# Row maxima of a causal attention: the mask added by VectorE inside the maximum, with a new order of the steps around it

## The chip, the core and the metric

The kernel runs on one core of a Trainium2 chip. The metric is the device time of one execution in microseconds (us); lower is better. Engines are named as in the profile: PE (TensorE, matmuls) with PEld (its weight loads), DVE (VectorE), ACT (ScalarE), POOL (GpSimd) and SP (which issues the transfers).

## The reference, cut to what matters

A decoder of two layers over 16 sequences of 256 tokens, 128 wide. Each layer has a self attention, a cross attention and a feed-forward part, each followed by a residual and a layer norm. The change touches the self attention of layer 1: 16 heads of 64, with a causal mask that is added.

```
scores = jnp.einsum('bqhi,bkhi->bhqk', Q, K) / jnp.sqrt(jnp.float32(HEAD_SIZE))
mask = jnp.triu(jnp.full((S, S), -10000.0, dtype=scores.dtype), k=1)
scores = scores + mask
probs = jax.nn.softmax(scores, axis=-1)
vals = jnp.einsum('bkhi,bhqk->bqhi', V, probs)
```

The kernel takes the row maximum of each head from scores in bf16 (queries in partitions), and computes the scores a second time, transposed and in fp32, for the exponentials. Only the first of the two, the maxima, is changed.

## The kernel before

The program has three parts. Part one does layer 0's attentions and the router, part two the experts, part three everything of layer 1. Part three is a loop of eight iterations over pairs of sequences, 0 and 1. Its work is cut into steps, written here with the sequence first: S(1,4) is step S number 4 of sequence 1. The steps that matter:

- For layer 1's self attention (L1): K, Q and V are projections; C casts Q and K to bf16 (two halves); S(s,0) to S(s,7) each compute the scores of two heads and reduce them to row maxima in `peak_w`; N turns the eight steps' maxima into a shift; T(s,g,k) computes transposed scores with shift and mask, which ACT exponentiates; P multiplies by the values; D, B, W and L divide, project and normalise.
- For the cross attention (L1X) and the feed-forward attention (L1F) the letters mean the same, with smaller shapes; XT is a transpose of the tokens, A1 and A2 transposes of L1F's output.

In an S step of L1, PE fills two banks of PSUM (a unit): four score matmuls (L704) and four mask matmuls (L711), which accumulate a causal mask that is held in bf16 (`masks`). DVE then takes the maxima of both banks in one reduction (L1281), 128 partitions by 1024 elements to four columns, and frees the unit.

Each engine runs its instructions in the order in which the steps stand in one list. The list is woven from six streams by a table, `TURNS3`: streams A and B are the main steps of sequences 0 and 1, C and D the early steps of the next pair (K, half of Q, S 4 to 7), E and F the values V. Each S, T and B step takes the next of two units of the ring "Q", in the order of the list (the two units of a T step of L1F are both); a step that fills a unit waits until the step that filled it last has been drained by DVE or ACT. Where PE changes the shape of its tiles between matmuls, `tilings` lists the shapes of a step, and `turned` picks which part comes first so that fewer changes are needed.

Of the kernel before, what the change touches and what calls it, by code (L numbers as in the profile page):

```python
# [6 lines left out]
BF16 = mybir.dt.bfloat16  # L7
# [109 lines left out]
def phase3_streams():  # L117
# [8 lines left out]

TURNS1 = ("A B D A C G B A2 B A C B G D B C B A2 D2 C D2 B A C D G C B D C2 B D G A B C D B E D B A D E D C D A "
          "G B F B F E G F A2 E B A2 E F A F2 G F B A2 B A F B A B A C B3 C G A C2 F")
TURNS3 = ("B3 A3 B D2 A D A D A B D F A D A F B A B A B D A C D3 B C F A C B D A F A B3 C D A E A E B E C B3 D "
          "A2 B2 A2 C B2 D C A C A C B C B2 C B A B A B A B E A B A D A C B2 A2 B A B A2 B2 A2 B A B A B C A B "  # L130
          "A B2 A2 B A3 C B C A B4 A B3 A B A B2 A B A B2 A B A4 B A3")
AHEAD1, AHEAD3 = (22, 17, 6, 0, 0, 0, 0), (16, 23, 15, 15, 4, 4)


# [44 lines left out]
def tilings(step):  # L179

    kind, a = step[0], step[1]
    narrow = not isinstance(a, Attn) or not a.big
    if kind in ("C", "CK", "D", "L", "RN", "RL", "Z", "Y"):
        return ()
    if kind in ("S", "T") and a in (L0, L1):
        return ((32, 128), (32, 32)) if narrow else ((64, 128), (64, 64))
    if kind in ("S", "T") and a is L1X:
        return ((128, 128),)
    if kind == "T" or kind == "S" and a is L1F:
        return ((32, 128),)  # L190
    if kind == "P":
        return {L1: ((128, 64), (128, 32)), L0X: ((128, 64),)}.get(a, ((128, 32),))
    if kind == "N" and narrow:
        return ((128, 32),)
    if kind == "R3":
        return ((64, 64),)
    if kind in ("R2", "VW") or (kind, a) == ("W", L1F):
        return ((128, 64),)
    return ((128, 128),)
# [37 lines left out]
def decoder_program(nc, inp, out):  # L237
    ctx = ExitStack()
    with ctx:
# [43 lines left out]
        gate_w = w_early[:, 512:576]  # L283
        gate_b = w_early[:, 576:640]
        sel_m = w_early[:, 0:256].bitcast(BF16).rearrange("p (g k) -> p g k", g=4)
        masks = w_early[:, 256:640].bitcast(BF16).rearrange("p (u c) -> p u c", u=2)
        b0_o = sb("b0_o", [128, 128])
        bx_o = sb("bx_o", [128, 128])

# [328 lines left out]
        def tensor_step(pe, v, step):  # L618
# [63 lines left out]
            elif kind == "S":  # L682
# [12 lines left out]
                if turned:  # L695
                    carry_wait(pe)
                if a is L1:
                    for part in (1, 0) if turned else (0, 1):
                        if part == 0:

                            for n, q0 in enumerate((128, 0)):
                                for u in range(2):
                                    r = rows64(u)
                                    last = mm(banks[:, u, 256 * n:256 * n + 256], qb[s][r, which, q0:q0 + 128],  # L704
                                              kb[s][r, which, :], start=(n == 0 and not turned), stop=(n == 1 and turned),
                                              skip_group_check=True)
                        else:
                            for u in range(2):
                                for w in range(2):
                                    r, o = rows64(w ^ u), rows64(w)  # L710
                                    last = mm(banks[o, u, 128:512], ident_add[r, r], masks[r, u, :],  # L711
                                              start=turned, stop=not turned, skip_group_check=True)
                elif a is L1X:
                    for t in range(2):
                        last = mm(banks[:, t, :], xb[s][:, 128 * t:128 * t + 128], a_xb[s][:, 512 * which:512 * which + 512],
# [505 lines left out]
        def vector_step(dve, v, step):  # L1221
# [37 lines left out]
            elif kind == "S":  # L1259
                which, banks, pk = S_STEPS[a][step[3]], v.pair(step), peak_of[a][s]  # L1260
                dve.wait_ge(*v.filled(step))
                if a is L1:
                    dst = peak_w[s][:, :, which % 2, which // 2:which // 2 + 65:64].rearrange("p n u -> p u n")
                    src = banks.rearrange("p u (n k) -> p u n k", n=2)
                elif a is L1X:
                    dst, src = peak_w[s][:, :, 0, 8 * which:8 * which + 8], banks.rearrange("p t (h k) -> p t h k", h=8)
                elif a is L0X:
                    dst, src = pk[:, :, 0:8], banks.rearrange("p t (h k) -> p t h k", h=8)
                else:
                    jp, part = which  # L1270
                    if a is L1F:
                        dst = pk[:, part, 4 * jp:4 * jp + 4].rearrange("p (j i) -> p j i", j=2)
                        src = banks.rearrange("p j (i k) -> p j i k", i=2)
                    elif part == "low":
                        dst = pk[:, 0, 8 * jp:8 * jp + 8].rearrange("p (j i) -> p j i", j=2)
                        src = banks.rearrange("p j (i k) -> p j i k", i=4)
                    else:
                        i0 = 0 if part == "high0" else 2
                        dst = pk[:, 1, 8 * jp:8 * jp + 8].rearrange("p (j i) -> p j i", j=2)[:, :, i0:i0 + 2]
                        src = banks.rearrange("p j (i k) -> p j i k", i=2)  # L1280
# [717 lines left out]
        def _(dve):  # L1998
# [52 lines left out]
            experts_vector(dve)  # L2051
            for s in AB:
                ms(shift_big[s], 0.0)
            for u in range(2):
                cp(masks[:, u, 0:256].rearrange("p (n k) -> p n k", n=2),
                   tri_s[:, 2 * u, :].unsqueeze(1).to_broadcast([128, 2, 128]))
            ms(masks[:, :, 256:384], -250.0)
            for r in range(0, 128, 32):
                rows = slice(r, r + 32)
                if r % 64 == 0:  # L2060
# [97 lines left out]
```

## Time and profile before

| | us |
|---|---|
| median of three runs | 1883.22 |
| lowest and highest | 1882.91, 1889.95 |
| the profiled execution | 1889.21 |
| its span, first to last instruction | 1887.4 |
| PE busy | 1628.9 (86%) |
| DVE busy | 1112.3 (59%) |
| ACT busy | 824.0 (44%) |

The profile is of one execution. The profiled one lies 6 us above the median, so a sum made against it is carried over to the median as a difference. Part three fills the span from about 720 us on; in its middle one iteration takes 141 us, of which PE is busy for 131 and DVE for 85.

### The profile page before, as it was taken

Reading aid. Unit: us, or ns where it says so; the run is one execution under the profiler, and the core shown is the slowest. Engines: PE = TensorE matmul, PEld = TensorE weight load, DVE = VectorE, ACT = ScalarE, POOL = GpSimd, SP = SyncE. Lnnn points to the kernel's source line nnn. Section 1 sums busy time; section 2 is a strip of 40 time slices with the busy share of each in tenths; the row PEclk is TensorE's granted clock in tenths of the full one; section 3 lists DMA queues with packets and bytes.
Section 4 is the critical chain, followed back from the end, with each engine's and each line's share of the span. In section 5 each row is a group of like instructions: output and inputs, shape, how many; then the busy total and the mean of one; then the engine's idle time right before and its main releaser. Section 6 shows DMA issues by size and latency. Waiting matters only on the chain.

```text
span 1887.4 us, 41666 instructions
## 1 busy us (share of the span) xinstructions
PE 1628.9 (86%) x17584; PEld 1061.5 (56%) x17616; DVE 1112.3 (59%) x2248; ACT 824.0 (44%) x1515; POOL 235.2 (12%) x392
## 2 busy tenths in 40 slices
PE   3899988999873767998998998998998998998985
PEld 1555555555542654665665665665665665665663
DVE  6187777777561345377376377376376376376353
ACT  1555665556520113435435435435435435435422
POOL 0011110111015330011011011011011011011011
PEclk9999999999876888999999999999999999999997
DMA  8421111111158241010011011011011011001000
GB/s 271 158 85 63 50 58 51 56 63 44 45 149 68 73 133 39 2 55 31 7 48 38 7 40 45 7 40 46 7 37 49 7 36 50 7 2 47 5 1 6
DMA packets 64810, 95.70 MB, mean 51 GB/s; under 512 B 9240, under 2 KB 47106, under 8 KB 63892
## 3 DMA queue, kind: packets, MB, share of 16 engines
q1 hardware_dynamic: 61491, 89.20, 14.3%
q0 software_dynamic: 2560, 3.46, 2.3%
q8 instruction: 142, 2.33, 0.5%
q10 hardware_dynamic: 576, 0.39, 0.1%
q14 instruction: 41, 0.33, 0.1%
HBM read 56.02 MB, written 38.80 MB: 50 GB/s over the span
## 4 chain that ended last, share of the span: by engine, by line
PE 55%; DVE 24%; ACT 7%; issue 6%; POOL 4%; another core or an unknown queue 3%; DMA 1%; DVEq 0%; ACTq 0%; SPq 0%; POOLq 0%; PEldq 0%
PE psum L990 7%; DVE peak L1281 5%; PE psum L804 5%; PE psum L898 5%; PE psum L647 3%; ACT prob L1158 3%; PE psum L662 3%; PE psum L885 3%; PE psum L672 3%; PE psum L856 2%; DVE w_shared L1281 2%; PE psum L813 2%; PE psum L799 2%; POOL rstd L1456 2%
## 5 line engine op out<-in xcount | busy, mean ns | idle before, releaser
L1158 ACT ACTIVATE prob<-psum 128x1024 f32<-128x1024 f32 (+1 forms) x352 | 322.7, 945 | 351.4 <-PE psum L793 107.5
L1281 DVE TENSOR_REDUCE w_shared<-psum 128x4 bf16<-128x1024 f32 (+1 forms) x160 | 194.2, 1223 | 190.1 <-PE psum L711 125.7
L1281 DVE TENSOR_REDUCE peak<-psum 128x4 bf16<-128x1024 f32 (+1 forms) x160 | 190.7, 1217 | 17.9 <-PE psum L736 11.8
L1453 POOL TENSOR_TENSOR rstd<-moments,eps 128x2 f32<-128x2 f32 x64 | 15.4, 240 | 1016.3 <-DVE moments L1203 1016.3
L804 PE MATMUL psum<-qt,kt 64*128 64x256 f32 x1024 | 131.4, 376 | 0.0
L898 PE MATMUL psum<-prob,v_big 128*64 128x256 f32 x1024 | 124.6, 385 | 0.2 <-issue 0.2
L804 PEld LDWEIGHTS psum<-qt,kt 64*128 64x128 f32 x1024 | 98.5, 189 | 10.8
L898 PEld LDWEIGHTS psum<-prob,v_big 128*64 128x64 f32 x1024 | 68.0, 136 | 43.0 <-issue 11.9
L939 PE MATMUL psum<-prob,va 128*32 128x256 f32 (+1 forms) x1536 | 88.1, 356 | 0.3 <-ACT prob L1158 0.2
L1309 DVE TENSOR_TENSOR qt<-qt,psum 128x1024 f32<-128x1024 f32 x32 | 38.3, 1217 | 84.7 <-PE psum L966 84.7
L1102 ACT ACTIVATE kt<-psum,b_qk 128x256 f32<-128x256 f32 x128 | 53.7, 470 | 51.2 <-PE psum L662 50.8
L1165 ACT COPY qt<-psum 128x512 f32<-128x512 f32 x64 | 37.6, 587 | 85.9 <-PE psum L898 85.9
L647 PE MATMUL psum<-xt,w_late 128*128 128x256 f32 x256 | 74.4, 429 | 0.6
L662 PE MATMUL psum<-xt,w_late 128*128 128x256 f32 x256 | 68.3, 396 | 5.9 <-ACT xt L1080 3.0
L1089 ACT ACTIVATE qt<-psum,b_qk 128x256 f32<-128x256 f32 x128 | 53.8, 473 | 37.6 <-PE psum L647 36.9
L672 PE MATMUL psum<-w_late,xt 128*128 128x512 f32 x128 | 67.7, 612 | 2.0 <-PEq L1059 1.2
L885 PE MATMUL psum<-prob,ones_g 128*32 128x128 f32 x2048 | 67.5, 275 | 0.0
L990 PE MATMUL psum<-w_late,prob 128*128 128x128 f32 x512 | 65.6, 286 | 0.8
L990 PEld LDWEIGHTS psum<-w_late,prob 128*128 128x128 f32 x512 | 61.4, 198 | 7.2 <-issue 6.9
L885 PEld LDWEIGHTS psum<-prob,ones_g 128*32 128x32 f32 x2048 | 52.5, 109 | 21.5 <-issue 21.5
L851 PE MATMUL psum<-shift_n,sel_h 32*128 32x384 bf16 (+1 forms) x384 | 38.5, 388 | 28.6 <-ACT prob L1158 16.7
L939 PEld LDWEIGHTS psum<-prob,va 128*32 128x32 f32 x1536 | 42.2, 111 | 35.2 <-issue 13.3
(327 smaller groups left out, 3248.6 us busy)
## 6 DMA issues: line engine op xcount, KB each, us to landing
zd<-kx SPq DMA_DIRECT2D x24, 512.0 KB, 5.7
union<-zd SPq DMA_DIRECT2D x16, 768.0 KB, 4.3
w_late<-ad SPq DMA_DIRECT2D x16, 512.0 KB, 3.7
w_late<-vd SPq DMA_DIRECT2D x16, 512.0 KB, 4.6
ad<-union SPq DMA_DIRECT2D x16, 256.0 KB, 2.2
vd<-union SPq DMA_DIRECT2D x16, 256.0 KB, 2.3
xg<-union SPq DMA_DIRECT2D x16, 192.0 KB, 2.0
w_late<-in_w1T SPq DMA_DIRECT2D x1, 2816.0 KB
```

What stands on the lines that cost most here:

```text
L647: last = mm(bank[:, j * 256:(j + 1) * 256], w[:, c * 128:(c + 1) * 128], x, start=True, stop=True)
L662: last = mm(bank[:, j * 256:(j + 1) * 256], w1_qkv[:, c * 128:(c + 1) * 128], xt[s][:, :], start=True, stop=True)
L672: last = mm(bank[:, :], xt[s][:, t * 128:(t + 1) * 128], w1_qkv[:, 2048 + 512 * half:2560 + 512 * half], start=True, stop=True)
L804: last = mm(banks[:, u, j * 256:(j + 1) * 256], kt[s][r, c, ktile * 128:(ktile + 1) * 128], qt[s][r, c, :], start=False, stop=turned, skip ...
L885: last = mm(sums[r:r + 32, 0:128], ones_g[:, u, g, :], prob[s][:, slot + 2 * k + u, c:c + 128], start=(g == 0 and k == 0 and u == 0), stop ...
L898: last = mm(bank[64 * u:64 * u + 64, j * 256:(j + 1) * 256], v_big[s][:, k, h * 64:(h + 1) * 64], prob[s][:, slot + 2 * k + u, j * 256:(j ...
L939: last = mm(bank[32 * j:32 * j + 32, c + q0:c + 256], lhs, p, start=(g == 0 and k == 0), stop=(k == 1), skip_group_check=True)
L990: last = mm(bank[:, t * 128:(t + 1) * 128], heads, w[:, u, :], start=(u == 0 and t == 0), stop=(u == 7), skip_group_check=True)
L1089: last = nc.scalar.activation(qt[s][:, c, :], bank[:, j * 256:(j + 1) * 256], ACT.Identity, bias=bias)
L1102: last = nc.scalar.activation(kt[s][:, c, :], bank[:, j * 256:(j + 1) * 256], ACT.Identity, bias=b1_qk[:, 8 + c:9 + c])
L1158: nc.scalar.activation(prob_of[a][s][:, slot + 2 * i:slot + 2 * i + 2, 0:n], v.pair(step, i)[:, :, 0:n], ACT.Exp, scale=a.scale).then_inc( ...
L1281: nc.vector.tensor_reduce(dst, src, axis=AX.X, op=ALU.max).then_inc(v.free(step), 1)
```

## The change

PE computes the bare scores. DVE adds the mask and takes the maximum in one operation, which takes one head and one half of the queries at a time: four operations of 128 by 256 in place of one reduction of 128 by 1024. The mask is now in fp32 in SBUF (`score_mask`), read as the second operand, and the sum is written back over the scores in PSUM. `TURNS3` has a new order.

```diff
-    if kind in ("S", "T") and a in (L0, L1):
+    if kind == "S" and a is L1:
+        return ((64, 128),)
+    if kind in ("S", "T") and a in (L0, L1):
...
-TURNS3 = ("B3 A3 B D2 A D A D A B D F A D A F B A B A B D A C D3 B C F A C B D A F A B3 C D A E A E B E C B3 D "
+TURNS3 = ("B4 D A3 D A D2 A B F A F A2 D F D B2 A3 B2 D2 C D A C B C F A D A C B2 A D C B E D A C B2 C D B2 E D "
...
-                    for part in (1, 0) if turned else (0, 1):
-                        if part == 0:
-                            for n, q0 in enumerate((128, 0)):
-                                for u in range(2):
-                                    r = rows64(u)
-                                    last = mm(banks[:, u, 256 * n:256 * n + 256], qb[s][r, which, q0:q0 + 128],
-                                              kb[s][r, which, :], start=(n == 0 and not turned), stop=(n == 1 and turned),
-                                              skip_group_check=True)
-                        else:
-                            for u in range(2):
-                                for w in range(2):
-                                    r, o = rows64(w ^ u), rows64(w)
-                                    last = mm(banks[o, u, 128:512], ident_add[r, r], masks[r, u, :],
-                                              start=turned, stop=not turned, skip_group_check=True)
+                    for n, q0 in enumerate((128, 0)):
+                        for u in range(2):
+                            r = rows64(u)
+                            last = mm(banks[:, u, 256 * n:256 * n + 256], qb[s][r, which, q0:q0 + 128], kb[s][r, which, :],
+                                      start=True, stop=True)
...
-                    dst = peak_w[s][:, :, which % 2, which // 2:which // 2 + 65:64].rearrange("p n u -> p u n")
-                    src = banks.rearrange("p u (n k) -> p u n k", n=2)
+                    for u in range(2):
+                        for n in range(2):
+                            scores, col = banks[:, u, 256 * n:256 * n + 256], which // 2 + 64 * u
+                            last = nc.vector.tensor_tensor_reduce(scores, scores, score_mask[:, 128 * n:128 * n + 256], 1.0, -BIG,
+                                                                  ALU.add, ALU.max, peak_w[s][:, n, which % 2, col:col + 1])
+                    last.then_inc(v.free(step), 1)
+                    return
...
-            for u in range(2):
-                cp(masks[:, u, 0:256].rearrange("p (n k) -> p n k", n=2),
-                   tri_s[:, 2 * u, :].unsqueeze(1).to_broadcast([128, 2, 128]))
-            ms(masks[:, :, 256:384], -250.0)
+            ms(score_mask[:, 0:128], 0.0)
+            ts(score_mask[:, 128:256], tri_s[:, 0, :], 320.0, None, ALU.mult)
+            ms(score_mask[:, 256:384], -80000.0)
```

How this stands in the built program, first on DVE. Before, between the end of L1F of sequence 1 (the layer norm of `summed1`) and the first S step of the next pair's sequence 1, each row with `w_shared` being one S step or two:

```order
L1281 TENSOR_REDUCE peak0<-psum 128x4 x3
L1324 TENSOR_TENSOR summed1<-psum,x_res1 128x256
L1198 BN_STATS stats1<-summed1 128x6 x2
L1203 BN_AGGR moments1<-stats1 128x2 x2
L1217 TENSOR_SCALAR x_out1<-summed1,moments1,rstd1 128x128 x2
L1229 CAST kb1<-kt1 128x1024
L1281 TENSOR_REDUCE w_shared<-psum 128x2x2 x2
L1316 RECIPROCAL rec0<-psum 128x16
```

The same place on DVE after the change, from the same reduction to the cast:

```order
L1278 TENSOR_REDUCE peak0<-psum 128x4 x3
L1321 TENSOR_TENSOR summed1<-psum,x_res1 128x256
L1190 BN_STATS stats1<-summed1 128x6 x2
L1195 BN_AGGR moments1<-stats1 128x2 x2
L1258 ISA psum,w_shared<-psum,w_early 128x256
L1258 ISA w_shared 128x1
L1258 ISA psum,w_shared<-psum,w_early 128x256
L1258 ISA w_shared 128x1
L1258 ISA psum,w_shared<-psum,w_early 128x256
L1258 ISA w_shared 128x1
L1209 TENSOR_SCALAR x_out1<-summed1,moments1,rstd1 128x128 x2
L1221 CAST kb1<-kt1 128x1024
```

(One of the step's four pairs of rows, which reads as the three shown, is left out.) One S step is now eight instructions: four over 128x256, each followed by one that writes a single column. The step is S(0,5); it has moved from behind the cast to between the sums and the output of L1F's layer norm.

On PE, before, from the output projection of L1F in sequence 1 (L980, `vx1`) to the first S step of sequence 1 (`kb1`):

```order
L980 MATMUL psum<-wf_o,vx1 64x128 x4
L770 MATMUL psum<-neg_ident,peak0 32x128 x8
L851 MATMUL psum<-shift_n0,sel_h 128x512 x4
L856 MATMUL psum<-qt0,kx 128x256 x8
L647 MATMUL psum<-xt1,w_late 128x256 x2
L851 MATMUL psum<-shift_n0,sel_h 128x512 x4
L856 MATMUL psum<-qt0,kx 128x256 x8
L647 MATMUL psum<-xt1,w_late 128x256 x2
L939 MATMUL psum<-prob0,va0 32x256 x8
L704 MATMUL psum<-kb0,qb0 128x256 x4
L711 MATMUL psum<-w_early,ident_add 64x384 x4
L939 MATMUL psum<-prob0,va0 32x256 x8
```

After the change, from the same projection (now L972) on:

```order
L972 MATMUL psum<-wf_o,vx1 64x128 x4
L703 MATMUL psum<-kb0,qb0 128x256 x4
L762 MATMUL psum<-neg_ident,peak0 32x128 x8
L649 MATMUL psum<-xt1,w_late 128x256 x2
L843 MATMUL psum<-shift_n0,sel_h 128x512 x4
L848 MATMUL psum<-qt0,kx 128x256 x8
L649 MATMUL psum<-xt1,w_late 128x256 x2
L843 MATMUL psum<-shift_n0,sel_h 128x512 x4
L848 MATMUL psum<-qt0,kx 128x256 x8
L674 MATMUL psum<-w_late,xt0 128x512
L931 MATMUL psum<-prob0,va0 32x256 x8
L703 MATMUL psum<-kb0,qb0 128x256 x4
```

S(0,5) (L703) now stands ahead of L1F's T steps (L843 with L848), both projections Q of sequence 1 (L649) ahead of the second T step, and V(0,3) (L674) has come in behind it; S(0,6), which stood later, follows the first P step (L931). No mask matmul stands behind an S step.

On PE, before, where L1F of sequence 1 begins: the transpose of its tokens (L631, `x_norm1`), the projection Q of L1F (L647, `xt_nested1`) and what stands between them:

```order
L912 MATMUL psum<-prob0,ones_x 32x128 x8
L631 MATMUL psum<-ident,x_norm1 128x128 x2
L912 MATMUL psum<-prob0,ones_x 32x128 x8
L662 MATMUL psum<-xt0,w_late 128x256 x2
L647 MATMUL psum<-xt_nested1,w0_qkv 128x256 x2
```

The same place after the change (transpose L633, projection L649):

```order
L904 MATMUL psum<-prob0,ones_x 32x128 x8
L633 MATMUL psum<-ident,x_norm1 128x128 x2
L904 MATMUL psum<-prob0,ones_x 32x128 x8
L649 MATMUL psum<-xt_nested1,w0_qkv 128x256 x2
L664 MATMUL psum<-xt0,w_late 128x256 x2
```

A projection K of sequence 0 (L662, now L664) stood between the two and now stands behind them.

## Rows read from the trace of the kernel before

**Rows 1.** The page: part 4, chain by engine; part 5, the V projections.

```profile
PE 55%; DVE 24%; ACT 7%; issue 6%; POOL 4%; another core or an unknown queue 3%; DMA 1%; DVEq 0%; ACTq 0%; SPq 0%; POOLq 0%; PEldq 0%
...
L672 PE MATMUL psum<-w_late,xt 128*128 128x512 f32 x128 | 67.7, 612 | 2.0 <-PEq L1059 1.2
```

**Rows 2.** Busy time by stretch; behind POOL: granted clock, DMA share, GB/s.

```profile
1153.27:1184.88 31.61, 25.72 (x262) 14.24 (x264) 21.94 (x36) 16.08 (x27) 3.48 (x7) 0.95 0.07 18
1184.88:1294.40 109.52, 105.51 (x1076) 73.12 (x1078) 64.07 (x111) 47.12 (x78) 10.19 (x21) 1.00 0.10 35
1160.00:1164.50 4.50, 2.03 (x22) 0.93 (x22) 4.43 (x7) 0.50 (x2) 0.00 (x0) 1.00 0.00 0
1164.50:1169.00 4.50, 3.96 (x24) 2.49 (x24) 2.10 (x7) 2.09 (x4) 1.60 (x3) 0.62 0.13 34
```

**Rows 3.** Timeline of PE around one S step: start, length (us).

```profile
1053.68 0.39 PE L704 MATMUL psum<-kb,qb 64*128 64x256 bf16 x4
1054.00 0.36 PE L711 MATMUL psum<-w_early,ident_add 64*64 64x384 bf16 x4
1054.29 1.95 PE L898 MATMUL psum<-prob,v_big 128*64 128x256 f32 x16
```

**Rows 4.** Groups of DVE instructions by form, the whole span.

```profile
L1281 DVE TENSOR_REDUCE w_shared<-psum 128x4 bf16<-128x1024 f32 x128 | 155.1, 1224 | 180.0 <-PE psum L711 125.7 <-PE psum L704 54.1
...
L1324 DVE TENSOR_TENSOR summed<-psum,x_res 128x256 f32<-128x256 f32 x64 | 26.9, 421 | 56.6 <-PE psum L990 48.5 <-PE psum L997 4.8 <-PE psum L980 1.7
...
L1203 DVE BATCH_NORM_AGGREGATE moments<-stats 128x2 f32<-128x6 f32 x128 | 15.9, 165 | 9.6 <-DVE stats L1198 0.5
...
L1376 DVE MEMSET qt<- 128x4 f32 x16 | 1.0, 62 | 2.9 <-DVE qt L1373 2.9
```

**Rows 5.** Timeline, 1153 to 1186 us: L1F, then the maxima of sequence 1.

```profile
1155.06 1.23 DVE L1281 TENSOR_REDUCE w_shared<-psum 128x4 bf16<-128x1024 f32 x1 [2.53 <-PE psum L711]
...
1163.89 0.41 DVE L1324 TENSOR_TENSOR summed<-psum,x_res 128x256 f32<-128x256 f32 x1
...
1164.80 0.61 PE L851 MATMUL psum<-shift_n,sel_h 32*128 32x512 bf16 x4 [0.48 <-ACT shift_n L1146]
...
1166.38 0.93 DVE L1217 TENSOR_SCALAR x_out<-summed,moments,rstd 128x128 f32<-128x128 f32 x2 [1.17 <-POOL rstd L1456]
...
1169.24 0.40 PE L851 MATMUL psum<-shift_n,sel_h 32*128 32x512 bf16 x4 [0.48 <-ACT prob L1158]
...
1170.53 1.94 ACT L1158 ACTIVATE prob<-psum 128x1024 f32<-128x1024 f32 x2 [0.70 <-PE psum L856]
...
1172.35 0.85 ACT L1089 ACTIVATE qt<-psum,b_qk 128x256 f32<-128x256 f32 x2
...
1173.22 1.23 DVE L1281 TENSOR_REDUCE w_shared<-psum 128x4 bf16<-128x1024 f32 x1 [5.31 <-PE psum L711]
1173.23 1.04 ACT L1119 CAST qb<-qt 128x1024 bf16<-128x1024 f32 x1
...
1175.06 1.23 DVE L1281 TENSOR_REDUCE w_shared<-psum 128x4 bf16<-128x1024 f32 x1 [0.61 <-PE psum L711]
...
1176.83 2.35 DVE L1281 TENSOR_REDUCE w_shared<-psum 128x4 bf16<-128x1024 f32 x2
...
1180.34 1.20 DVE L1281 TENSOR_REDUCE w_shared<-psum 128x4 bf16<-128x1024 f32 x1
...
1182.44 2.35 DVE L1281 TENSOR_REDUCE w_shared<-psum 128x4 bf16<-128x1024 f32 x2
...
1184.88 0.10 PEld L799 LDWEIGHTS psum<-shift,w_early 64*128 64x128 bf16 x2
```

**Rows 6.** Timeline: a wait on an S step, and L1F's tokens before their projection.

```profile
1059.19 0.10 PEld L799 LDWEIGHTS psum<-shift,w_early 64*128 64x128 bf16 x2 [0.44 <-DVE w_shared L1281]
...
1134.15 1.27 ACT L1075 ACTIVATE xt_nested<-psum,bf_cols 128x64 f32<-128x64 f32 x4 [0.40 <-PE psum L631]
...
1135.47 0.74 PEld L647 LDWEIGHTS psum<-xt_nested,w_qkv 128*128 128x128 f32 x4
```

More of the change, by code:

```diff
@@ L128 @@
           "G B F B F E G F A2 E B A2 E F A F2 G F B A2 B A F B A B A C B3 C G A C2 F")
-TURNS3 = ("B3 A3 B D2 A D A D A B D F A D A F B A B A B D A C D3 B C F A C B D A F A B3 C D A E A E B E C B3 D "
-          "A2 B2 A2 C B2 D C A C A C B C B2 C B A B A B A B E A B A D A C B2 A2 B A B A2 B2 A2 B A B A B C A B "
-          "A B2 A2 B A3 C B C A B4 A B3 A B A B2 A B A B2 A B A4 B A3")
+TURNS3 = ("B4 D A3 D A D2 A B F A F A2 D F D B2 A3 B2 D2 C D A C B C F A D A C B2 A D C B E D A C B2 C D B2 E D "
+          "B A2 B A B C A B A2 C3 B3 A B2 A B2 A E A B A D B A C B A B A4 B2 C B A B A B2 A E A C A B A B2 A B "
+          "A3 C B A B A B3 A B A B2 A B3 A B A B A2 B A5 B2 A")
 AHEAD1, AHEAD3 = (22, 17, 6, 0, 0, 0, 0), (16, 23, 15, 15, 4, 4)
@@ L285, in decoder_program @@
         sel_m = w_early[:, 0:256].bitcast(BF16).rearrange("p (g k) -> p g k", g=4)
-        masks = w_early[:, 256:640].bitcast(BF16).rearrange("p (u c) -> p u c", u=2)
+        score_mask = w_early[:, 256:640]
         b0_o = sb("b0_o", [128, 128])
```

## The prediction

> **What bounds the kernel.** I read the chain of work that ended last first: PE holds 55% of it and DVE 24% [rows 1]. An average of that kind hides the stages, so next came busy time by stretch. I cut one iteration of part three in two. From 1184.88 to 1294.40 us PE is busy for 105.5 of 109.5 us: PE sets the time there, and a matmul less is time won. From 1153.27 to 1184.88, where L1F runs and the maxima of sequence 1 are taken, PE is busy for 25.7 of 31.6 us, and DVE for 21.9 [rows 2]. The timeline of that stretch shows why: PE waits for reductions, and from 1175.06 on DVE works almost without a gap, six S steps with A1, the layer norm sums and the output between them, until T(1,0,1) starts at 1184.88, when the last of the six has drained its unit [rows 5]. So the change takes work from PE, which sets 109 us of an iteration, and gives work to DVE, which sets much of the other 32.
>
> **What is removed.** In an S step the score matmuls start at 1053.68, the mask matmuls at 1054.00, the next step at 1054.29 [rows 3]: the mask costs PE 0.29 us from start to start, the change of tile shape included. I take 0.3. There are 16 S steps in an iteration. In the new order seven of them lie where PE sets the time: S(0,0) to S(0,3) among the T steps, S(1,4) to S(1,6) among the projections. That wins 7 x 0.3 = 2.1 us. The other nine lie in the stretch that DVE sets; there a shorter S step on PE only makes PE wait longer.
>
> **What an S step costs on DVE.** Before, 1.224 us; two in a row take 2.35, so one starts about 0.1 before the last has ended [rows 4, 5]. After, four operations over 128x256, each followed by an instruction that writes one column. No row shows this operation. The nearest row for the large half, PSUM and SBUF in, 128x256 in fp32, takes 0.421. For the small half the nearest is a memset of four columns, with no input as here, 0.062; a statistic of two columns takes 0.165 [rows 4]. Without any overlap the step is 4 x (0.421 + 0.062) = 1.93 us. If every large one starts 0.1 early, as the reductions do, it is about 1.6. I take 1.8, nearer to the upper value because each small instruction needs the end of the large one. The bounds: 1.2, no dearer than the reduction, and 4 x (0.421 + 0.165) = 2.34.
>
> The fixed part can be read off: 1.224 us for 1024 columns and 0.421 for 256 leave 1.05 ns a column and about 0.15 us for each instruction [rows 4], so eight instructions in place of one pay it again and again. The Trainium skill, VectorE: DVE Perf Modes, in the section on the TRN2 errata, speaks against such a change: a fixed latency is paid by each instruction, so many small tiles pay it for each tile. By its formula for a PSUM source an operation over 256 columns takes 120 + 256 cycles at 0.96 GHz, an estimate of 0.39 us, with which the step would be 1.82 us and the sum below would not change by more than 2 us; the trace's 0.421 is near it.
>
> **What this does to the stretch that DVE sets**, with 1.8 for the step, times as in [rows 5]. (a) L1F of sequence 0: S(1,7) and S(0,4) stand ahead of its maxima on DVE, which begin with the S step at 1155.06. They add 2 x (1.8 - 1.22) and give back 0.3 at the start, so L1F's layer norm sums for sequence 1 move from 1163.89 to about 1164.75. (b) S(0,5) now stands behind these sums. L1F's first T step of sequence 0 takes both units of the ring, one of which S(0,5) has, so it waits for it: 1164.75 + 1.2 for the sums (from 1179.18, where the pair of S steps ends, to 1180.34) + 1.8 = 1167.8, against 1164.80 before. (c) From that T step to the maxima of sequence 1: fill 1.3 (1169.24 to 1170.53), exponential 1.94, then on ACT a projection 0.85 and the cast 1.04, which the new order puts ahead of the second exponential, and half of that one until a unit is free: PE can fill S(0,6) at about 1173.9 and DVE starts it at about 1174.5. S(1,0) follows at 1176.3, against 1175.06. The 5.31 us for which DVE waited ahead of S(0,5) stay. (d) From S(1,0) to T(1,0,1): five S steps now (S(1,0) to S(1,3), then S(0,7)), 9.0, with A1 0.55, the sums 1.2, POOL's answer 1.17, which S(1,3) covered before and nothing covers now, and the output 0.9. That is 12.8, so T(1,0,1) starts at 1189.15 in place of 1184.88, 4.3 later. V(0,3) has been moved into this stretch from the one that PE sets; 67.7 us over 64 such steps are 1.06 each [rows 1]. Net loss 3.25 us an iteration. Nine S steps are on this path, so 0.1 us on the step is 0.9 us here.
>
> **What else moves.** T(1,2,1) stands one T step behind S(0,1), on its unit. In such a place PE waited 0.44 us before [rows 6]; with 1.8 for 1.23 it waits 0.57 more. L1F's first projection of sequence 1 reads tokens that ACT writes from 1134.15 for 1.27 us; it started at 1135.47 because K(0,1) filled the time [rows 6]. K now stands behind it, only sums of about 0.45 us remain, and 0.85 us lie bare. The setup of the mask (three small instructions for three) lies under part two's wait for the experts. No transfer changes, and none stands behind an S step on SP's or POOL's queue.
>
> **The sum.** An iteration: -2.1 + 3.25 + 0.57 + 0.85 = +2.6 us. The S steps run eight times, so +20 us. The profiled execution took 1889.2, 6 above the median; carried over, 1883.2 + 20 = 1903 us. Ten S steps count in all, so 0.1 us on the step is 8 us: 1.65 gives about 1891, 1.93 about 1914. No loss is left at about 1.55.
>
> **The rivals.** First, faster: the pair of instructions runs into itself on DVE, the small one under the tail of the large one, and a large one at little more than its columns, 256 x 1.05 ns = 0.27. Then a step takes about 1.2 to 1.4 us and the seven masks win: 20 - 80 x (0.4 to 0.6) gives 1871 to 1855. It decides from a step of 1.43 downward, which is where the 0.5% begins that I take as what a measurement of this kernel can tell from no change. For it speaks the 0.1 of overlap between reductions; against it that the small one reads the result of the large one. Second, the loss is eaten: PE's work in the stretch that DVE sets (V(0,3), the two projections Q) was moved there by the new order, and my sum gives it only V(0,3); with one or two us more of such work, or a step near 1.6, it ends between 1874 and 1892. Third, dearer: the small instruction costs what the statistic does, 2.34 for the step, 1946; or the clock. From 1160 to 1164.5, where PE was busy for 2.03 of 4.5 us, the granted clock was 1.00, and in the next 4.5 us it was 0.62 [rows 2], a mean of the full 2.4 GHz and of 1.2. With DVE slower, PE is emptier still between 1176 and 1189, and the T steps behind it could run at 1.2 GHz: 1 to 1.5 us an iteration, 1911 to 1915 with the rest as summed. The Trainium skill, TensorE: Matmul & The Clock Gate, says in its part on the clock gate that the engine's default is the low clock and that activity releases it; the fall after 1164.5 agrees.
>
> **Chances.** Dearer step as summed (1.65 to 2.0, up to about 1920): 0.46. Much dearer or the clock, above that: 0.12. Loss eaten: 0.20. Faster: 0.22. So faster by over 0.5% 0.22, within it 0.20, slower 0.58. The likeliest case's own range is 1891 to 1920. The range for all, with about a tenth left out on each side, is 1864 to 1934.
>
> **What would show it.** In the new profile: a large operation of 0.40 to 0.43 us and a small one near 0.06, 16 x 8 pairs of four; PE's L711 group gone and its 0.3 us in each S step; T(1,0,1) about 4 us later behind L1F than before; DVE busy for about 94 us of an iteration, not 85; more of the chain on DVE; an iteration of about 143.5 us. I am wrong if a step takes 1.4 us or less, if PE's stretch shrinks by more than 2 us an iteration, or if L1F's first T step doesn't wait for S(0,5).

## The result, and the profile after

The changed kernel takes 1897.2 us (median of 32 runs; 1888.6 to 1903.4), the kernel before 1885.4 (32 runs). The ratio is 1.0055, 95% interval 1.0044 to 1.0067: slower by about 10 us. The forecast was 1903 us, slower, with 1864 to 1934 as its range. The direction held, the loss is half of the one forecast, and the runs below show that it is not made up as the working had it.

The chain of work that ended last, after; it answers to [rows 1]:

```profile
PE 49%; DVE 30%; issue 6%; ACT 6%; POOL 4%; another core or an unknown queue 3%; DMA 1%; DVEq 0%; ACTq 0%; SPq 0%; POOLq 0%; PEldq 0%
```

PE has lost six points of the chain and DVE has gained as many. The groups of the changed step, by form (behind the count: busy us, mean ns; then idle time ahead), answer to the L1281 row of [rows 4]:

```profile
L1258 DVE CUSTOM_DVE_ANT_0 psum<-psum,w_early 128x256 f32<-128x256 f32 x512 | 201.0, 458 | 116.8 <-PE psum L703 116.6 <-issue 0.2
L1258 DVE DVE_READ_ACCUMULATOR2_ANT w_shared<- 128x1 bf16 x512 | 73.0, 143 | 0.0
```

By these means a step would be 4 x (0.458 + 0.143) = 2.40 us. The timeline of DVE (start, length) shows that it isn't, since the rows overlap. Two S steps in a row, then the end of the run:

```profile
1175.88 0.43 DVE L1258 CUSTOM_DVE_ANT_0 psum<-psum,w_early 128x256 f32<-128x256 f32 x1 [0.64 <-PE psum L703]
1176.23 0.14 DVE L1258 DVE_READ_ACCUMULATOR2_ANT w_shared<- 128x1 bf16 x1
1176.23 0.47 DVE L1258 CUSTOM_DVE_ANT_0 psum<-psum,w_early 128x256 f32<-128x256 f32 x1
1176.62 0.14 DVE L1258 DVE_READ_ACCUMULATOR2_ANT w_shared<- 128x1 bf16 x1
1176.62 0.47 DVE L1258 CUSTOM_DVE_ANT_0 psum<-psum,w_early 128x256 f32<-128x256 f32 x1
...
1177.38 0.47 DVE L1258 CUSTOM_DVE_ANT_0 psum<-psum,w_early 128x256 f32<-128x256 f32 x1
...
1184.11 0.42 DVE L1321 TENSOR_TENSOR summed<-psum,x_res 128x256 f32<-128x256 f32 x1
...
1186.62 0.93 DVE L1209 TENSOR_SCALAR x_out<-summed,moments,rstd 128x128 f32<-128x128 f32 x2 [1.17 <-POOL rstd L1453]
1187.47 0.42 DVE L1258 CUSTOM_DVE_ANT_0 psum<-psum,w_early 128x256 f32<-128x256 f32 x1
```

Each instruction that reads the accumulator starts together with the next large operation, and the large ones start 0.384 us apart (eight of them in the 3.07 us ahead of 1184.11). So a step takes 1.54 us from start to start, against 1.15 before (a pair of reductions in 2.35, the second of them 1.20 [rows 5]).

To see where an iteration gains and loses I cut it in four. I runs from L1F's first projection of sequence 1 to that of sequence 0, II to the shift matmuls of T(1,0,1) (its mask, 0.23 us, stands behind them before the change and ahead of them after), III to T(0,3,1), the last T step of layer 1, and IV to the next iteration. Busy time by stretch (PE, PEld, DVE, ACT, POOL; then granted clock, DMA share, GB/s), first the kernel before, one iteration, I to IV:

```profile
1419.38:1437.06 17.68, 16.08 (x133) 11.13 (x132) 14.20 (x27) 10.63 (x23) 2.89 (x7) 1.00 0.17 60
1437.06:1468.79 31.73, 25.73 (x262) 14.17 (x264) 22.14 (x36) 16.09 (x27) 3.47 (x7) 0.95 0.06 18
1468.79:1512.92 44.13, 44.06 (x566) 28.98 (x563) 11.97 (x19) 19.01 (x22) 0.00 (x1) 1.00 0.01 2
1512.92:1561.03 48.11, 45.59 (x385) 32.95 (x384) 37.68 (x66) 18.07 (x35) 7.83 (x16) 1.00 0.17 56
```

After, the same iteration, and stretch II of two others:

```profile
1424.52:1441.00 16.48, 14.98 (x120) 10.50 (x120) 13.42 (x26) 8.83 (x19) 3.00 (x7) 1.00 0.18 64
1441.00:1476.06 35.06, 27.19 (x232) 14.14 (x232) 25.96 (x100) 16.23 (x28) 3.47 (x7) 0.85 0.05 13
1476.06:1518.96 42.90, 42.38 (x548) 28.68 (x544) 13.50 (x47) 18.72 (x22) 0.00 (x0) 1.00 0.02 5
1518.96:1567.77 48.81, 45.75 (x382) 32.84 (x381) 38.33 (x87) 19.12 (x39) 7.74 (x16) 1.00 0.17 55
...
1154.92:1189.48 34.56, 26.76 (x233) 14.12 (x234) 25.96 (x100) 16.23 (x28) 3.47 (x7) 0.90 0.05 13
...
1010.30:1046.72 36.42, 28.91 (x232) 15.24 (x232) 25.97 (x100) 16.01 (x28) 3.47 (x7) 0.81 0.05 13
```

Stretch II is 3.1 us longer (its median before is 31.92, over five iterations), I and III are 1.2 shorter each, IV is 0.7 longer: +1.4 us an iteration in the middle of the loop. Eight times that is 11 us; in the two profiles the last iteration, with no pair behind it, is 1.6 us shorter after the change. The rows of stretch II also hang on the clock: the same steps take 34.56 us in the iteration whose mean granted clock is 0.90, 35.06 at 0.85 and 36.42 at 0.81.

### The profile page after: what moved, and what is told of

It is laid out like the page before. It is cut to its first block, busy times and chain, and to the rows that moved or that the text cites. A ratio compares the mean times of both kernels' runs of the same rounds, so it can differ in the third digit from the quotient of the medians.

```text
span 1894.9 us, 41530 instructions
## 1 busy us (share of the span) xinstructions
PE 1610.6 (85%) x17072; PEld 1052.3 (56%) x17104; DVE 1154.4 (61%) x3144; ACT 816.4 (43%) x1515; POOL 234.8 (12%) x392
## 4 chain that ended last, share of the span: by engine, by line
PE 49%; DVE 30%; issue 6%; ACT 6%; POOL 4%; another core or an unknown queue 3%; DMA 1%; DVEq 0%; ACTq 0%; SPq 0%; POOLq 0%; PEldq 0%
PE psum L982 6%; DVE peak L1278 5%; DVE psum L1258 5%; PE psum L890 5%; PE psum L796 4%; ACT prob L1150 3%; PE psum L805 3%; PE psum L877 3%; PE psum L649 3%; PE psum L674 3%; PE psum L664 2%; PE psum L848 2%; POOL rstd L1453 2%; PE psum L791 2%
## 5 line engine op out<-in xcount | busy, mean ns | idle before, releaser
L1258 DVE CUSTOM_DVE_ANT_0 psum<-psum,w_early 128x256 f32<-128x256 f32 x512 | 201.0, 458 | 116.8 <-PE psum L703 116.6
L931 PE MATMUL psum<-prob,va 128*32 128x256 f32 (+1 forms) x1536 | 89.6, 356 | 0.5 <-ACT prob L1150 0.4
L649 PE MATMUL psum<-xt,w_late 128*128 128x256 f32 x256 | 84.1, 465 | 1.1 <-ACT qt L1081 0.3
L1244 DVE TENSOR_TENSOR v_big<-psum,w_late 128x512 f32<-128x512 f32 x64 | 43.9, 685 | 48.8 <-PE psum L674 47.8
L674 PE MATMUL psum<-w_late,xt 128*128 128x512 f32 x128 | 68.7, 629 | 5.2 <-ACT xt L1072 3.0
L1258 DVE DVE_READ_ACCUMULATOR2_ANT w_shared<- 128x1 bf16 x512 | 73.0, 143 | 0.0
L703 PE MATMUL psum<-kb,qb 64*128 64x256 bf16 x512 | 53.5, 291 | 17.9 <-DVE w_shared L1258 14.7
L664 PE MATMUL psum<-xt,w_late 128*128 128x256 f32 x256 | 67.0, 390 | 0.9 <-ACT xt L1072 0.6
L649 PEld LDWEIGHTS psum<-xt,w_late 128*128 128x128 f32 x256 | 53.8, 228 | 20.2 <-issue 7.0
```

Of the source, the lines that this page charges most:

```text
L649: last = mm(bank[:, j * 256:(j + 1) * 256], w[:, c * 128:(c + 1) * 128], x, start=True, stop=True)
L664: last = mm(bank[:, j * 256:(j + 1) * 256], w1_qkv[:, c * 128:(c + 1) * 128], xt[s][:, :], start=True, stop=True)
L674: last = mm(bank[:, :], xt[s][:, t * 128:(t + 1) * 128], w1_qkv[:, 2048 + 512 * half:2560 + 512 * half], start=True, stop=True)
L931: last = mm(bank[32 * j:32 * j + 32, c + q0:c + 256], lhs, p, start=(g == 0 and k == 0), stop=(k == 1), skip_group_check=True)
L1258: last = nc.vector.tensor_tensor_reduce(scores, scores, score_mask[:, 128 * n:128 * n + 256], 1.0, -BIG, ALU.add, ALU.max, peak_w[s][:, n, ...
```

## The experiments

Theory A, from the prediction, with the step's price as just read: the maxima on DVE cost (1.54 - 1.15) on about ten steps of an iteration, the masks win PE 2.1 us, and the order is about neutral. Theory B: the new order makes the loss. All kernels were timed in five rounds beside the kernel before. "Before" is its median in the same rounds; I to IV are medians of five iterations, read as in the windows above (us).

| kernel | us (runs) | before | ratio (95%) | I | II | III | IV |
|---|---|---|---|---|---|---|---|
| before | 1885.4 (32) | | | 17.69 | 31.92 | 44.13 | 48.10 |
| changed | 1897.2 (32) | 1885.4 | 1.0055 (1.0044-1.0067) | 16.49 | 35.06 | 42.90 | 48.81 |
| e1 order alone | 1892.1 (12) | 1887.3 | 1.0039 (1.0018-1.0060) | 16.55 | 33.77 | 43.53 | 49.51 |
| e2 operation alone | 1897.6 (6) | 1887.3 | 1.0076 (1.0047-1.0105) | 18.10 | 33.87 | 43.09 | 48.33 |
| e3 no mask, new order | 1871.3 (11) | 1887.3 | 0.9925 (0.9902-0.9948) | 16.55 | 32.29 | 42.49 | 48.65 |
| e4 no mask, old order | 1867.6 (6) | 1887.3 | 0.9912 (0.9884-0.9941) | 17.69 | 31.40 | 42.68 | 48.03 |
| e5 128 keys, new order | 1871.3 (11) | 1881.8 | 0.9939 (0.9921-0.9956) | 16.54 | 32.26 | 42.42 | 48.48 |
| e6 128 keys, PE masks | 1870.7 (8) | 1881.8 | 0.9937 (0.9916-0.9958) | 17.59 | 30.83 | 43.59 | 48.00 |
| e7 K ahead | 1895.2 (6) | 1881.8 | 1.0064 (1.0040-1.0087) | 16.23 | 35.06 | 42.90 | 49.12 |
| e8 V back | 1905.2 (6) | 1881.8 | 1.0120 (1.0094-1.0145) | 17.67 | 34.92 | 42.90 | 48.83 |
| e9 S back | 1909.9 (5) | 1885.6 | 1.0138 (1.0115-1.0160) | 16.49 | 37.15 | 43.36 | 48.82 |
| e10 mixture, new order | 1867.6 (6) | 1885.6 | 0.9904 (0.9884-0.9925) | 16.55 | 32.20 | 42.42 | 48.49 |
| e11 mixture, old order, V moved | 1885.7 (12) | 1885.6 | 1.0001 (0.9985-1.0017) | 17.84 | 32.07 | 42.93 | 48.08 |
| e12 mixture, old order | 1867.0 (6) | 1883.0 | 0.9922 (0.9908-0.9936) | 17.84 | 31.20 | 42.93 | 48.06 |

**e1 and e2: the two halves of the change.** e1 is the kernel before with the new `TURNS3`, e2 the changed kernel with the old one.

```diff
 # e1, on the kernel before; e2 the reverse on the changed kernel
-TURNS3 = ("B3 A3 B D2 A D A D A B D F A D A F B A B A B D A C D3 B C F A C B D A F A B3 C D A E A E B E C B3 D "
+TURNS3 = ("B4 D A3 D A D2 A B F A F A2 D F D B2 A3 B2 D2 C D A C B C F A D A C B2 A D C B E D A C B2 C D B2 E D "
```

> The kernel before with nothing changed but the order of part three, which is the new one; the masks stay on TensorE and the maxima on one reduction. Theory A (the price of the maxima on VectorE makes the loss: 1.54 us a step from start to start in place of 1.15, on ten steps of an iteration, against seven masks of 0.3 us won): the change's +1.4 us an iteration is +1.8 of operation and about -0.4 of order, so this kernel is within 0.5% of before, 1878 to 1888 us. Theory B (the new order makes the loss, the operation is about free): 1894 to 1900 us, as the changed kernel.

> The changed kernel with the old order of part three: the operation alone. Theory A: +1.8 us an iteration, 1895 to 1903 us. Theory B: 1880 to 1888 us, no different from before.

Neither theory holds alone. The operation in the old order costs 0.76%, as A said. But the order alone costs 0.39% where A had it neutral, and with both the loss is 0.55%, less than the sum. Eight times the 1.5 us by which e1's median iteration is longer would be 12 us; 0.39% is 7. In its profile two early iterations and the next to last are no longer than before, and the last one is 3.6 us shorter.

**e3 and e4: no mask at all.** The S steps of layer 1 add no mask, so their maxima are those of all 256 keys; the T steps mask as ever.

```diff
                 if a is L1:
-                    for u in range(2):
-                        for n in range(2):
...
+                    dst = peak_w[s][:, :, which % 2, which // 2:which // 2 + 65:64].rearrange("p n u -> p u n")
+                    src = banks.rearrange("p u (n k) -> p u n k", n=2)
```

> The changed kernel with the mask left out altogether: VectorE takes the maxima of the bare scores with the one reduction of the kernel before, in the new order. The output is then not exactly the reference's softmax shift; the time shows what the dear step costs. Theory A: ten steps of an iteration become 0.39 us shorter, 31 us in all, about 1866 us (1858 to 1875). Theory B: the order holds the time, 1888 to 1898 us.

> The kernel before with the mask left out altogether (no mask matmuls, one reduction of the bare scores), in the old order: what TensorE's masks are worth. Theory A: 2.1 us an iteration, some 17 us, 1864 to 1872 us. Theory B puts no number on this one; if it stays within 0.5% of before, then the masks cost TensorE nothing and the change had nothing to win.

Both as A said, within its ranges. The stretches of e1, e3 and the changed kernel split the change, since each differs from the one before by one thing. From e1 to e3 PE loses its masks: II -1.48, III -1.04, IV -0.86, in all -3.38. From e3 to the changed kernel DVE's step goes from 1.15 to 1.54: II +2.77, III +0.41, IV +0.16, I -0.06, in all +3.28, or 8.4 steps of 0.39. From before to e1 the order: +1.52.

The two rows of stretch II, first e1, then e3:

```profile
1438.62:1472.39 33.77, 28.45 (x270) 14.64 (x271) 23.03 (x37) 16.12 (x28) 3.48 (x7) 0.90 0.05 13
```

```profile
1422.32:1454.61 32.29, 25.80 (x232) 13.52 (x234) 23.03 (x37) 16.24 (x28) 3.48 (x7) 0.89 0.05 13
```

DVE's work is the same 23.03 us in both, and yet the stretch that DVE was said to set is 1.48 us shorter once PE has no masks.

The order's share hangs on the clock. Below is stretch II of e1 in an earlier iteration, with PE's timeline there: the last maxima of L1F (L748), L1F's output projection (L980), Q(1,0) (L647) and L1F's first T step (L851); then the same four rows of the iteration above:

```profile
1009.69:1042.27 32.58, 27.26 (x268) 14.25 (x269) 22.93 (x37) 16.13 (x28) 3.49 (x7) 0.95 0.05 14
...
1017.92 0.39 PE L748 MATMUL psum<-kb,qb 32*128 32x512 bf16 x2 [1.74 <-DVE peak L1281]
...
1019.14 0.66 PE L980 MATMUL psum<-wf_o,vx 128*64 128x128 f32 x8 [0.46 <-ACT vx L1172]
...
1020.67 2.08 PE L647 MATMUL psum<-xt,w_late 128*128 128x256 f32 x4
1022.68 0.61 PE L851 MATMUL psum<-shift_n,sel_h 32*128 32x512 bf16 x4
```

```profile
1446.84 0.51 PE L748 MATMUL psum<-kb,qb 32*128 32x512 bf16 x2 [1.74 <-DVE peak L1281]
...
1448.43 1.12 PE L980 MATMUL psum<-wf_o,vx 128*64 128x128 f32 x8 [0.46 <-ACT vx L1172]
...
1450.82 2.08 PE L647 MATMUL psum<-xt,w_late 128*128 128x256 f32 x4
1452.83 0.61 PE L851 MATMUL psum<-shift_n,sel_h 32*128 32x512 bf16 x4
```

Both iterations run alike until 8.2 us behind L1F's projection, where PE has just waited 1.74 us for DVE (L748). Then the granted clock falls to 0.5 in the later one, while in the earlier one it stays at 1.00 for some 2 us more, and the T step starts 14.21 us after L1F's projection in place of 12.99. Stretch II takes 33.77 us in the five iterations of e1 at 0.90, and 32.58 and 32.50 in the two at 0.95; the kernel before takes 31.82 and 31.73 in its two at 0.95. So at 0.95 the order adds about 0.8 us to stretch II (0.23 of it the mask that has moved in from III), and 1.2 us more come where the clock falls earlier. The changed kernel has no iteration at 0.95. Its 35.06 is at 0.85, where e3's 32.29 is at 0.89, so the +2.77 holds the 0.50 read above; at a like clock the step's price is some 2.8 us an iteration, seven steps of 0.39.

**e5 and e6: fewer columns.** Queries 0 to 127 can see keys 0 to 127 alone, so the other half of their scores need be neither computed nor reduced. e5 does this in the changed kernel, e6 in the kernel before, with two reductions for one; in both the score matmuls (not shown) shrink with the columns.

```diff
 # e5
...
-                            scores, col = banks[:, u, 256 * n:256 * n + 256], which // 2 + 64 * u
+                            scores, col = banks[:, u, 256 * n:256 + 128 * n], which // 2 + 64 * u
...
 # e6
...
-                                    last = mm(banks[o, u, 128:512], ident_add[r, r], masks[r, u, :],
+                                    last = mm(banks[o, u, 128:384], ident_add[r, r], masks[r, u, 0:256],
...
```

> The changed kernel, new order, but the half of the queries that may see only the first 128 keys takes its scores and its maximum over these 128 alone (the other 128 are masked anyhow, so the maxima are the same). Theory A (an operation costs some 1.05 ns a column and the step's price counts on about eight steps of an iteration): two of four operations fall from 0.384 to about 0.25 us from start to start, the step from 1.54 to 1.27, 18 us in all, 1875 to 1882 us. Rival (the price is that of the pair of instructions, not of its columns): the short operation still takes 0.35, the step 1.47, 1890 to 1896 us.

> The kernel before, old order, masks on TensorE, with the same cut: 128 keys for that half, a mask matmul of 256 columns in place of 384, and two reductions of 512 and 256 in place of one of 1024. Theory A: the step on VectorE falls from 1.15 to about 0.95 us (13 us in all), and TensorE saves about 0.1 us a step where it sets the time (6 to 9 us): 1864 to 1873 us. Rival (a second reduction's fixed part eats the columns saved): 1878 to 1886 us.

One step of e5 in the timeline of DVE:

```profile
1175.93 0.33 DVE L1258 CUSTOM_DVE_ANT_0 psum<-psum,w_early 128x128 f32<-128x128 f32 x1
1176.18 0.14 DVE L1258 DVE_READ_ACCUMULATOR2_ANT w_shared<- 128x1 bf16 x1
1176.18 0.46 DVE L1258 CUSTOM_DVE_ANT_0 psum<-psum,w_early 128x256 f32<-128x256 f32 x1
```

The short operation lets the next start after 0.25 us, as A said: the price goes by columns, 1.04 ns each, plus about 0.12. e5 is still faster than A's range (II -2.80 us from the changed kernel, where eight steps of 0.27 are 2.2). Its clock is part of that: four of its five iterations are at 0.95, and the one at 0.85, the changed kernel's, takes 33.35 us, 1.71 less than there. e6 falls into A's. Both beat the kernel before.

**e7 to e9: single steps of the order put back.** In the list of steps:

```diff
 # e7
+('K', L1, 0, 3)
 ('Q', L1F, 1, 0)
-('K', L1, 0, 3)
 # e8
+('V', L1, 0, 3)
 ('XT', L1F, 0, 0)
...
-('V', L1, 0, 3)
 # e9
-('S', L1, 0, 5)
...
 ('T', L1F, 0, 0, 0)
...
 ('P', L1F, 0, 0)
+('S', L1, 0, 5)
...
-('S', L1, 0, 6)
...
 ('Q', L1, 0, 0)
+('S', L1, 0, 6)
```

> The changed kernel with one step moved in its order: layer 1's last K projection of sequence 0 goes back ahead of L1F's first Q projection, so that it fills the time in which the tokens of that projection are written. Theory A (0.7 to 0.85 us lie bare there in each iteration): 6 us less, 1889 to 1893 us. Rival (the wait there is only moved to the next step): 1895 to 1899 us.

The rival: 1.0064 against 1.0055 for the changed kernel. The timeline of PE, changed kernel, then e7:

```profile
1424.52 1.13 PE L649 MATMUL psum<-xt_nested,w_qkv 128*128 128x256 f32 x4 [0.59 <-ACT xt_nested L1067]
1425.49 1.03 PE L664 MATMUL psum<-xt,w_late 128*128 128x256 f32 x4
1426.66 1.05 PE L958 MATMUL psum<-rdiag,spread_b 128*128 128x256 bf16 x8
```

```profile
1424.08 1.03 PE L649 MATMUL psum<-xt_nested,w_qkv 128*128 128x256 f32 x4
1425.92 1.05 PE L958 MATMUL psum<-rdiag,spread_b 128*128 128x256 bf16 x8 [0.81 <-DVE rdiag L1296]
```

The wait of 0.59 for the tokens is gone, and the next step waits 0.81 for DVE's `rdiag`, which the K projection covered before.

> The changed kernel with one step moved in its order: the last V projection of sequence 0 goes back ahead of L1F's tokens of sequence 0, out of the stretch that VectorE sets. Theory A: the projection's 1.06 us count wherever it stands, one stretch gains what the other loses, 1894 to 1900 us. Rival 1 (in the new place it delays the S step that starts VectorE's run, and its drain too): 1886 to 1892 us. Rival 2 (in the new place it fills a wait): 1902 to 1907 us.

Rival 2: from the changed kernel I is 1.18 longer, and II only 0.14 shorter (medians; II of e8 spreads from 34.34 to 35.52). In its new place V(0,3) stands almost wholly in time that PE would have waited.

> The changed kernel with two steps put back in its order: S(0,5), which the new order puts ahead of L1F's first T step of sequence 0, goes behind L1F's P step as in the kernel before, and S(0,6) to the place that it had among the last ones. Theory A (that T step waits for S(0,5), and starts 14.4 us after L1F's projection in place of 11.6, of which about 1 us an iteration reaches the end of the stretch): 1 us an iteration less, 1887 to 1891 us. Rival (VectorE's run of S steps takes one more step of 1.54 us in exchange): 1895 to 1902 us.

Both fall: by the ratios (1.0138 against 1.0055) it is 15 us slower than the changed kernel. The timeline of PE up to L1F's first T step (L843, L848), changed kernel, then e9:

```profile
1452.27 0.61 PE L703 MATMUL psum<-kb,qb 64*128 64x256 bf16 x4
1452.81 0.41 PE L762 MATMUL psum<-neg_ident,peak 128*32 128x128 bf16 x8
1453.14 1.96 PE L649 MATMUL psum<-xt,w_late 128*128 128x256 f32 x4
1455.41 0.40 PE L843 MATMUL psum<-shift_n,sel_h 32*128 32x512 bf16 x4 [0.30 <-DVE w_shared L1258]
1455.62 1.04 PE L848 MATMUL psum<-qt,kx 32*128 32x256 f32 x16
```

```profile
1460.05 0.41 PE L762 MATMUL psum<-neg_ident,peak 128*32 128x128 bf16 x8
1460.73 2.04 PE L649 MATMUL psum<-xt,w_late 128*128 128x256 f32 x4 [0.28 <-DVE summed L1321]
1462.71 0.61 PE L843 MATMUL psum<-shift_n,sel_h 32*128 32x512 bf16 x4
1463.11 1.92 PE L848 MATMUL psum<-qt,kx 32*128 32x256 f32 x16
```

In the changed kernel the T step waits 0.30 us for S(0,5), but ahead of it stands Q(1,0) (L649), which takes 1.96 us there, at a granted clock of 0.56, and 1.13 where the clock is 1.00. Without S(0,5) the T step starts 13.46 us after L1F's projection (at 1449.25) in this iteration, 13.93 in the median of seven, in place of 14.41 (after 1441.00), still 2 us or more later than the 11.5 of before. In exchange DVE's run ahead of T(1,0,1) has seven S steps for six; II is 2.1 us longer, and III 0.5.

**e10 to e12: each mask where it is cheaper.** Keys as in e5 and e6. S(0,0) to S(0,3) and S(1,4) to S(1,6) are masked on DVE, the other nine on PE with two reductions; PE's mask is kept once for a head and read for both halves of the queries. e10 has the new order, e12 the old one, e11 the old one with V(0,3) behind L1F's second T step of sequence 0.

```diff
+BARE = {(L1, s, i) for s, i in ((0, 0), (0, 1), (0, 2), (0, 3), (1, 4), (1, 5), (1, 6))}
...
+                    bare = step[1:] in BARE
+                    for part in (0,) if bare else (1, 0) if turned else (0, 1):
...
+                    if step[1:] in BARE:
+                        for u in range(2):
+                            for n in range(2):
+                                scores, col = banks[:, u, 256 * n:256 + 128 * n], which // 2 + 64 * u
```

> New order, 128 keys for the half of the queries that sees no more, and each S step masked where it is cheaper: the seven that lie where TensorE sets the time on VectorE, the nine in the stretch that VectorE sets on TensorE with two reductions. Theory A (each engine is charged only where it has room): an iteration of about 139 us against 142.0 before, 1856 to 1864 us. Rival (what each form gains alone does not add up, since the order was made for one form): 1866 to 1873 us, no better than either alone.

> The same mixture in the order of the kernel before, with the one move of the new order that paid by itself (the last V projection of sequence 0 behind L1F's second T step). Theory A: an iteration of about 138 us, 1848 to 1856 us, the fastest of all. Rival (as for the other mixture): 1866 to 1873 us.

> The mixture in the order of the kernel before, now without the moved V projection. Theory A (in that order the V projection stood in a wait of 1.9 us for a layer norm and cost nothing there, so moving it away won nothing and put its 1.06 us into the next stretch; the mixture itself is sound): an iteration of 139.4 us against 142.0 before, 1860 to 1868 us. Rival (the mixture itself doesn't pay in this order): 1878 to 1888 us, as with the moved projection.

e10 ran at 1867.6, in the rival's range: 0.9904, the lowest ratio of the twelve, but its interval overlaps those of e3, e4, e5, e6 and e12, and it was timed beside none of these. What each form gains alone doesn't add up. e11 won nothing. Its timeline of PE at the layer norm's transpose (L635), then that of e12:

```profile
1424.72 1.03 PE L863 MATMUL psum<-qt,kx 32*128 32x256 f32 x16
1427.65 0.44 PE L635 MATMUL psum<-ident,x_norm 128*128 128x128 f32 x2 [1.90 <-DVE x_norm L1218]
```

```profile
1416.92 1.03 PE L863 MATMUL psum<-qt,kx 32*128 32x256 f32 x16
1417.88 1.12 PE L676 MATMUL psum<-w_late,xt 128*128 128x512 f32 x2
1419.85 0.44 PE L635 MATMUL psum<-ident,x_norm 128*128 128x128 f32 x2 [0.85 <-DVE x_norm L1218]
```

In the old order V(0,3) (L676) fills a wait for the layer norm. Moved away it leaves I as long (17.84 in both), and II takes 0.87 more. Over eight iterations that is 7 us of the 15 that lie between the ratios of e11 and e12; the profiled execution of e11, 1879.6 us, is the fastest of its twelve, and the rest stays open. With it back, the mixture gives 0.9922, as A expected.

## Why the prediction was right, and where its steps were not

It had +2.6 us an iteration; +1.4 was measured. Sorted as the runs split the change, its working gave the masks -2.4 (seven of 0.3, and 0.3 at the first maxima), the step's price 10 x (1.8 - 1.22) = +5.8, and so -0.8 to the order. The runs show -3.4, +3.3 and +1.5. The three errors are -1.0, -2.5 and +2.3, and two of them nearly cancel: that the time fell among the likeliest case's 1891 to 1920 is in part luck. None of the three signs of being wrong came (1.54 us for the step, 1.7 less in the stretches that PE sets, a wait for S(0,5)), though the last two were near.

- **The step's price: dearer, as said; its size and the reason given for it off.** It took 1.8 us, "because each small instruction needs the end of the large one". The trace has 1.54: the small one, recorded at 0.143 where 0.06 was counted, runs beside the next large one. That is the first rival's mechanism, at a price between its 1.2 to 1.4 and the likeliest case's 1.65. The 10 steps were somewhat too many (8.4, or seven at a like clock). The Trainium skill, VectorE: DVE Perf Modes, in the section on the TRN2 errata, gives 120 cycles and one for each column from PSUM to SBUF, at 0.96 GHz, by which 256 columns are an estimate of 0.39 us and 128 of 0.26. The trace's 0.384 and 0.25 from start to start agree, though the sums here go back to PSUM; the read adds nothing.
- **"No loss is left at about 1.55"** was wrong: at 1.54 the kernel lost 10 us. What it lacked is the order, 2.3 us an iteration dearer than counted, of which the masks gave back 1.0 more than counted.
- **The masks where PE sets the time: right.** III and IV win 1.90 us together for seven masks, against 2.1. **Of the nine steps in the stretch that DVE sets, "there a shorter S step on PE only makes PE wait longer": wrong.** II wins 1.48 (about 1.1 in the iterations of e1 and e3 at a clock of 0.95), and 1.27 of it is there when the run of S steps ahead of T(1,0,1) begins (22.05 us after L1F's projection in e1, 20.78 in e3). Up to that point PE sets parts of the stretch.
- **L1F's first T step: the time right, the cause mostly not.** Step (b) had it wait for S(0,5) and start 14.5 us after L1F's projection. It starts 14.4 after, but waits only 0.30 for S(0,5), and without that step it starts at 13.5 to 13.9 (e9). The sum left out the projection Q(1,0), which the second rival names, and which the new order puts ahead of the T step, where it takes 1.96 us; and it left out the clock. e1, where DVE's step is as before, has the same delay (14.2) in its iterations at 0.90, and 13.0 and 13.4 at 0.95.
- **Steps (c) and (d): nearly right.** S(1,0) starts 22.97 us behind L1F's projection (at 1463.97) for the 23.0 of the working, and T(1,0,1) 12.1 us after it for 12.8. POOL's 1.17 us lie bare, as (d) had it (the row at 1186.62 above).
- **V(0,3) out of PE's stretch: right in the new order** (e8: 1.18 less in I, 0.14 more in II; 1.06 was counted). In the old order a wait hid it, and moving it won nothing (e11).
- **The wait of T(1,2,1): right in size.** 0.57 more was counted; e3, with the short step, has no wait there, and the changed kernel has 0.52, with 0.41 on III. The row after, on the timeline of PE:

```profile
1485.29 0.30 PE L785 MATMUL psum<-tri_t,ident_add 64*64 64x256 bf16 x4 [0.52 <-DVE w_shared L1258]
```

- **0.85 us bare behind L1F's tokens: a wait, but not a loss to be had back.** 0.59 is there, and e7 shows that filling it opens 0.81 at the next step. What of IV's +0.71 it makes stays open, since S(1,6) has moved from I into IV too.
- **The clock, part of the third rival: it came, and the working has no term for it.** A second fall in stretch II appears after the change (0.59 from 1468.00 to 1471.00; the kernel before has 1.00 at its run of S steps). Its Q projection takes 2.08 us, but T(1,0,1), two steps on, waits for DVE anyhow:

```profile
1468.90 2.08 PE L649 MATMUL psum<-xt,w_late 128*128 128x256 f32 x4
...
1475.83 0.30 PE L785 MATMUL psum<-tri_t,ident_add 64*64 64x256 bf16 x4 [1.03 <-DVE w_shared L1258]
```

The first fall costs more. From 1447.00 on it is 0.67, 0.50 and 0.69 in steps of 3 us, where the kernel before has 0.85, 0.58 and 1.00 from 1446.06 on. In e1 1.2 us hang on when it begins, near the rival's 1 to 1.5; in the changed kernel 0.50 lie between 0.90 and 0.85, and 1.86 between 0.90 and 0.81. At 0.95 an iteration of e1 takes 142.2 and 142.5 us against 141.7 of the kernel before, so only 0.5 to 0.8 of the order's +1.5 is there without a deeper fall. No run held the clock, so the share in the changed kernel isn't known.

## What to carry to other kernels

When work moves from one engine to another and the order of the program changes with it, cost the two apart, and walk each engine's own list in the new order up to every step that the sum rests on: a step can be late for what stands ahead of it on its own engine, not only for what it waits for. A stretch in which one engine is busy most of the time still holds parts that the other sets. Compare iterations of one kernel at different granted clocks before a difference between kernels is put down to their work. And before an operation moves, ask whether it is needed: leaving out the scores that are masked anyhow won (e5, e6), where moving the mask lost. Maxima without any mask (e3, e4) won as much; as a softmax's shift cancels, they would serve while no row's exponentials underflow, and no run here tells on which data that holds.

## What the runs showed of the hardware

An operation on VectorE with a maximum of its own is two instructions, and the second, recorded at 143 ns, is hidden under the next operation: 0.384 us from start to start over 256 columns, 0.25 over 128. The sum of recorded lengths (0.60 us a pair) overstates a row of them by half.

The granted clock fell at different moments in iterations of the same kernel that had run alike, to 0.02 us, up to there: in e1 PE was busy for 0.49 of the 2 us from 1015.69 and for 0.48 of those from 1444.62, and in the next 2 us the clock was 1.00 in the first case and 0.59 in the second. L1F's output projection then took 0.66 and 1.12 us, and stretch II 32.58 and 33.77.
